# The final sums of the last batch on GpSimd, in gated cross-attention with a mixture of experts

## The diff under test

The three adds of batch 3 (rows 6 and 7 of `x_sb`) move from DVE to GpSimd, which does them after its last scatter, in the same order of the sums. DVE keeps the nine adds of batches 0 to 2. A semaphore of its own, `last_sum_ok`, orders GpSimd's adds and releases the last store.

```diff
@@ SyncE
             for b in range(B):
-                sp.wait_ge(sum_ok, B * (SUMS - 1) + b + 1)
+                if b < B - 1:
+                    sp.wait_ge(sum_ok, (B - 1) * (SUMS - 1) + b + 1)
+                else:
+                    sp.wait_ge(last_sum_ok, SUMS)
                 sp.dma_start(of[:, TB * b:TB * b + TB, :], res[:, TB * b:TB * b + TB, :]).then_inc(stored, 16)
@@ GpSimd, after the loop over the blocks
+            rows = slice(NT - TB, NT)
+            pool.wait_ge(shared_ok, NT)
+            for n in range(SUMS):
+                i = (NB + n) % SUMS
+                pool.wait_ge(sum_ld[i][B - 1], 16)
+                pool.tensor_tensor(res[:, rows, :], x_sb[:, rows, :], acc[:, i, rows, :], ALU.add).then_inc(last_sum_ok, 1)
+                pool.wait_ge(last_sum_ok, n + 1)
@@ DVE
             for n in range(SUMS):
                 i = (NB + n) % SUMS
-                for b in range(B):
+                for b in range(B - 1):
                     rows = slice(TB * b, TB * b + TB)
                     dve.wait_ge(sum_ld[i][b], 16)
                     if n:
-                        dve.wait_ge(sum_ok, B * (n - 1) + b + 1)
+                        dve.wait_ge(sum_ok, (B - 1) * (n - 1) + b + 1)
                     else:
                         dve.wait_ge(shared_ok, NT)
                     dve.tensor_tensor(res[:, rows, :], x_sb[:, rows, :], acc[:, i, rows, :], ALU.add).then_inc(sum_ok, 1)
```

More of the change, by code:

```diff
@@ L230, in gated_cross_attention_moe @@
         sum_ld = [[sem(f"sum_ld{i}_{b}") for b in range(B)] for i in range(SUMS)]
-        sum_ok, stored = sem("sum_ok"), sem("stored")
+        sum_ok, last_sum_ok, stored = sem("sum_ok"), sem("last_sum_ok"), sem("stored")
         norm0_ok = sem("norm0_ok")
```

## The program it belongs to

```python
# x: (4, 256, 256); cross-attention with 32 heads over ctx (4, 256, 128), then a mixture of experts
x = x + tanh(g_xattn) * cross_attention(layernorm(x), ctx_1024, ...)
flat = layernorm(x).reshape(1024, 256)
shared = (expert(flat, shared 0) + expert(flat, shared 1)) / 2
probs = softmax(flat @ router_w + router_b)          # 32 experts
gates = the top 6 of each row, scaled to sum 1, else 0
routed = sum over e of gates[:, e] * (relu(flat @ rw1[e] + rb1[e]) @ rw2[e] + rb2[e])
out = x + tanh(g_ffn) * (shared + routed)
```

## Baseline

| | us |
|---|---|
| median of 3 runs | 404.68 |
| lowest and highest run | 401.33, 408.31 |
| the profiled execution's own time | 402.14 |
| its span in the trace | 400.4 |
| PE busy | 336.3 (84%) |
| DVE busy | 245.4 (61%) |
| POOL (GpSimd) busy | 214.8 (54%) |

### Its profile

The page is one execution under the profiler, slowest core; times in us unless marked ns, Lnnn a source line. Parts: engine busy times, 40 slices in busy tenths (PEclk is TensorE's granted clock), DMA queues, the critical chain, the costliest instruction groups (busy, mean ns, idle before and its releaser), DMA issues.

```text
span 400.4 us, 8584 instructions
## 1 busy us (share of the span) xinstructions
PE 336.3 (84%) x2574; PEld 263.7 (66%) x2574; DVE 245.4 (61%) x765; ACT 213.8 (53%) x536; POOL 214.8 (54%) x242
## 2 busy tenths in 40 slices
PE   8789999999999997523667799999999999999900
PEld 5577666666666555422444589998999899989800
DVE  7997788788788868575440145554545454545526
ACT  4795899988988862110203255555555555555400
POOL 8465331101211112677777248788878887888840
PEclk9999999999999999666659999999999999999975
DMA  7799999983032041133333538888888888887589
GB/s 225 215 308 310 307 335 323 342 180 117 2 86 61 2 120 29 70 112 111 112 113 111 163 70 141 141 150 145 146 141 141 146 142 139 146 143 128 68 168 304
DMA packets 63295, 62.20 MB, mean 155 GB/s; under 512 B 6258, under 2 KB 61588, under 8 KB 63252
## 3 DMA queue, kind: packets, MB, share of 16 engines
q1 hardware_dynamic: 48532, 44.60, 38.3%
q0 software_dynamic: 13680, 17.05, 26.6%
q10 hardware_dynamic: 1040, 0.01, 0.1%
HBM read 29.01 MB, written 32.63 MB: 154 GB/s over the span
## 4 chain that ended last, share of the span: by engine, by line
PE 62%; DVE 14%; ACT 11%; DMA 6%; issue 4%; POOL 1%; SPq 0%; POOLq 0%; DVEq 0%; ACTq 0%
PE psum L1477 15%; PE psum L1459 11%; ACT probs L549 5%; PE psum L1186 5%; PE psum L1233 5%; DMA sum<-ob,xs 4%; PE psum L1395 4%; PE psum L1450 4%; PE psum L1468 4%; PE psum L1374 3%; DVE nmax L821 3%; PE psum L1204 2%; PE psum L1286 2%; PE psum L1087 2%; ACT Vx L631 1%
## 5 line engine op out<-in xcount | busy, mean ns | idle before, releaser
L470 POOL DMA_INDIRECT sum<-ob,xs x79 | 123.0, 1557 | 39.4 <-DVE ob L1057 34.5
L821 DVE TENSOR_REDUCE nmax<-psum 128x2 f32<-128x512 f32 x128 | 79.4, 683 | 10.4 <-PE psum L1186 9.7
L1477 PE MATMUL psum<-w,hT 88*128 (+1 forms) x316 | 81.5, 380 | 0.0
L549 ACT ACTIVATE probs<-psum 128x512 f32<-128x512 f32 x128 | 69.5, 597 | 12.5 <-PE psum L1204 11.4
L1057 DVE TENSOR_SCALAR ob<-psum,gate 128x256 f32<-128x256 f32 x79 | 38.2, 484 | 48.2 <-PE psum L1477 46.1
L668 ACT ACTIVATE hT<-psum,b1b 88x128 f32<-88x128 f32 x158 | 48.8, 358 | 35.2 <-PE psum L1468 35.2
L1459 PE MATMUL psum<-w,xT 128*128 x316 | 60.4, 314 | 0.3 <-ACT xT L659 0.3
L1477 PEld LDWEIGHTS psum<-w,hT 88*128 88x128 f32 (+1 forms) x316 | 53.8, 190 | 4.6 <-issue 0.3
L462 POOL DMA_INDIRECT rows_by_block<-Vx,slot x48 | 46.3, 966 | 18.0 <-issue 14.3
L414 POOL CAST Qx<-nmax 128x8 fp32r<-128x8 f32 x32 | 6.3, 197 | 84.0 <-DVE nmax L821 84.0
L659 ACT ACTIVATE xT<-psum 128x256 f32<-128x256 f32 x79 | 30.2, 383 | 38.9 <-PE psum L1450 38.9
(11 more groups left out here) (177 smaller groups left out, 476.4 us busy)
## 6 DMA issues: line engine op xcount, KB each, us to landing
rows_by_block<-blank SPq DMA_DIRECT2D x1, 10744.0 KB, 38.2
xs<-rows_by_block SPq DMA_DIRECT2D x79, 136.0 KB, 2.6
w<-in_L_ffn_rw_dram SPq DMA_DIRECT2D x2, 2816.0 KB, 21.3
w<-in_L_ffn_rw_dram SPq DMA_DIRECT2D x16, 352.0 KB
sum<-blank SPq DMA_DIRECT2D x3, 1152.0 KB, 13.5
w<-sum SPq DMA_DIRECT2D x12, 256.0 KB, 5.5
sum<-ob,xs POOLq DMA_INDIRECT x79, 4.0
x_sb<-in_x_dram SPq DMA_DIRECT2D x4, 256.0 KB, 4.0
```

Of the source, the lines that this page charges most:

```text
L470: pool.indirect_dma_start(yd[i], bass.IndirectOffsetOnAxis(ap=xs[b % ROWS_AHEAD][:, X_ID:X_ID + 1].bitcast(U32), axis=0), ob[i][:, :], Non ...
L549: act.activation(probs[g % 2][:, :, n, :], st_bank(g, n)[:, :].rearrange("p (t q) -> p t q", t=TB), ACT.Exp, scale=SCALE).then_inc(exp_ok, 1)
L821: dve.tensor_reduce(nmax[i % 2][:, :, n], S_BANK[(4 * i + n) % SB][:, :].rearrange("p (t k) -> p t k", t=TB), AX.X, ALU.max, negate=True). ...
L1477: ins = pe.matmul(Y_BANK[b % 2][:, 0:D], hT[b % 2][0:rows, c, :], w2[0:rows, bass.ds(expert[b], 1), c, :].rearrange("p a n -> p (a n)"), s ...
```

## A guess before measuring

The prediction took the loads to bound the tail: 0 for the loads, +0.7 us for the last add, 0 for the last store, so 404.7 + 0.7 = 405.4 us, between 401.8 and 408.6 us.

## Measured

Slower: a run takes 0.98% more time than it did.

| | before | after |
|---|---|---|
| median, us | 404.02 (8 runs, 401.33 to 408.31) | 407.62 (8 runs, 406.22 to 408.36) |
| ratio to before | | 1.0098, 95% interval 1.0065 to 1.0131 |
| span of the profiled execution, us | 400.4 | 405.3 |

What follows compares the result with a forecast made beforehand.

Steps and rivals of the forecast that it cites:

- The loads bound the tail and DVE keeps step with them: In the last 17 us, loads set the pace; two adds taken off DVE were hidden, so 0 for the loads.
- The first three stores may start up to 0.7 us sooner: At the tail's four stores: the first three could start up to 0.7 us earlier, but the last sets the end.
- The last add grows from 0.69 to 1.35 or 1.45 us: Batch 3's last add, behind the last load, moves to GpSimd and takes about 1.35 to 1.45 us: +0.7 us.
- 0 for the last store, and the last store sets the end: After the last add, a store of 2.2 us stays unchanged, adding 0, and the span ends with it.
- GpSimd and DVE hold each other up, with GpSimd's adds four times as long: Rival, in the tail: three chained GpSimd adds of 5.4 us each, end 9 us later, about 414 us; slower by over 2%: 0.03.

## Afterwards

### Why the prediction had the direction right and the size too small

The prediction was 405.4 us, +0.7 us, with a range of 401.8 to 408.6 us. The measured time lies in the range, but the range was about as wide as the spread of the runs before, ten times the forecast effect, and would have held no change at all and a gain too; that it held the result says nothing for the sum. The changed kernel took 407.62 us, ratio 1.0098 (1.0065 to 1.0131), and in a second comparison 405.38 us, ratio 1.0043 (1.0010 to 1.0075). Both ratios allow a loss of 2.6 to 3.0 us, which is about four times the forecast.

**The main cause.** Every engine closes the program with a DRAIN, and GpSimd's took 4.15 us from when its last add was done. Before, GpSimd had nothing to do after its last scatter, and its DRAIN ended at 393.1 us of 400.4 us. The change made GpSimd the engine that works last: its third add ended at 400.7 us, its DRAIN at 405.1 us, and SyncE, which had seen the last store land at 403.1 us, waited 2.0 us for it. The end of the span moved from 2.8 to 4.6 us behind the last add: +1.8 us. With all twelve adds left on DVE and only a one-column clear of 0.10 us on GpSimd after the last of them, the kernel was slower by a ratio of 1.0042 (1.0015 to 1.0068), and its span ended 4.5 us behind the last add. With the third add of batch 3 put back on DVE, and the two others left on GpSimd, it took 403.50 us, ratio 1.0018 (0.9987 to 1.0048), and its span ended 3.1 us behind the last add.

**"The loads bound the tail and DVE keeps step with them": right.** DVE's first add of each of the last two sums had to wait for a load after the change, 0.75 and 0.54 us, and the tail did not become shorter. The two adds taken off DVE ahead of the last load bought nothing.

**"The first three stores may start up to 0.7 us sooner": wrong, without cost.** The first store started 1.36 us ahead of the landing of the last load before (395.51 against 396.87 us) and only 0.78 us ahead of it after (398.39 against 399.17 us). DVE's add of batch 0, which releases that store, ran beside an add of GpSimd and took 1.23 instead of 0.69 us.

**"The last add grows from 0.69 to 1.35 or 1.45 us": right.** It took 1.38 us, and with its start 0.14 instead of 0.02 us after the landing the term is +0.8 us. The other two GpSimd adds took 1.26 us each. The Trainium skill, GPSIMD Engine Reference, section Engine selection, calls GpSimd about twice as slow as VectorE for two-input elementwise work; this trace agrees, with 1.26 to 1.38 us against 0.69 us, 1.8 to 2.0 times.

**"0 for the last store, and the last store sets the end": the step that failed.** The store itself was unchanged (2.2 us at the median from issue to landing, as before), but it no longer set the end. The prediction followed data up to the last store and left out that the program ends only when every engine has closed. The records of the kernel before held the sign: a GpSimd DRAIN of 10.5 us, harmless where it stood, ending 7 us before the stores were seen. The sum should have been +0.8 for the add and +1.8 for the DRAIN.

**The rival, "GpSimd and DVE hold each other up, with GpSimd's adds four times as long": a real effect, put far too large, and all but off the path.** GpSimd's adds took 1.26 to 1.38 us even while DVE added. It was mainly DVE that was held up, in the add that each of the first two overlapped (1.15 and 1.23 instead of 0.69 us). The first time the wait for the next load took it in; the second time DVE's last add still ended at 399.56 us, 1.1 us ahead of GpSimd's. What reached the path is GpSimd's last add at 1.38 instead of 1.26 us, 0.1 us. With GpSimd doing only the third add of batch 3, which overlaps with no add of DVE, the ratio was 1.0097, not below that of the full change.

**What is not settled.** The tail accounts for +2.6 us. The first comparison's middle is at +4 us and the second's at +1.7 us. Executions of one kernel differ by several us, and the granted clock of TensorE goes with it. A straight line through the spans and mean clocks of 45 runs of the kernel before gives about 2.0 us more of span for a mean clock lower by 0.01. The changed kernel's mean clock was 0.924 in the first comparison and 0.929 in the second; by that line, as an estimate, about 1 us of the 2.0 us between their mean times goes with the clock, and the kernel was the same. What is left open is the stage of the expert blocks. From the first scatter to the last it took 149.3 and 150.5 us in two executions of the changed kernel and 149.7 us with the three adds of batch 0 on GpSimd instead, against 148.5 us before and 148.5 to 148.7 us in the four other variants. The edit does not touch the code of that stage, and no run tells whether the 0.8 to 2.0 us belong to these programs or to the executions. The intervals of the ratios, 2.1 to 2.8 us wide, exclude neither.

### What to carry to other kernels

At the end of a program, ask not only when the last store lands but when each engine issues its last instruction, and add that engine's closing DRAIN to it. In this kernel, work for GpSimd near the end had to be over some 4 us before the last store was seen: the same three adds given to it for the batch that is loaded first, instead of last, gave a ratio of 1.0020 (0.9988 to 1.0051). All kernels here issue 79 scatters from GpSimd; no run shows how long its DRAIN is in a program without them. And an engine whose operations stand in a closed row need not be the limit; if the next load lands just as it gets there, work taken from it becomes idle time.

### What the runs showed of the hardware

GpSimd's closing DRAIN took 4154 ns in five profiled executions, of four kernels, and in those of two more kernels it ended 4.2 us after the last operation, whether the last thing ahead of it was an add of 1.26 us, a clear of 0.10 us, or only a wait. The other engines' were shorter. These are the closing instructions of the kernel before:

```profile
L66 ACTq DRAIN  x1: 646/646/646, 379.4 to 379.4; - x1
L66 PEldq DRAIN  x1: 1008/1008/1008, 380.3 to 380.3; - x1
...
L66 DVEq DRAIN  x1: 728/728/728, 396.9 to 396.9; - x1
```

That of GpSimd right behind the last scatter was recorded with 10.5 us in the kernel before; what it waited for there, no run shows.

Two-operand adds of DVE and GpSimd slowed each other when they overlapped. DVE's adds over the changed kernel, by their line (minimum, median, maximum in ns), and a piece of its timeline:

```profile
L1087 DVE TENSOR_TENSOR x_sb<-x_sb,w x9: 677/691/1228, 389.7 to 398.9; 128x512 f32<-128x512 f32 x9
```

```profile
397.13 1.23 DVE L1087 TENSOR_TENSOR x_sb<-x_sb,w 128x512 f32<-128x512 f32 x1 [0.54 <-DMA w<-sum]
```

The DVE add that ran beside GpSimd's of 396.55 us took 1.23 us instead of 0.69 us, and GpSimd's third add, which began while DVE's last was still running, 1.38 instead of 1.26 us. The Trainium skill, GPSIMD Engine Reference, section Specifications, says that GpSimd shares its interfaces to SBUF, the on-chip memory that holds these tiles, with VectorE, with contention for DVE instructions that have two SBUF inputs; this trace agrees, with the 1.23 us.
